# Node one-hots of two tiles per batch made by ScalarE in the summing stage of a graph network kernel

### What does this kernel compute?

```python
def _L0_gnn_ref(u, weights, edge_index):
    row, col = (edge_index[0], edge_index[1])
    diff = u[col] - u[row]
    weighted_diff = weights[:, None] * diff
    return jax.ops.segment_sum(weighted_diff, row, num_segments=u.shape[0])
...
h = jnp.maximum(_layernorm(x, axis=-1), 0.0)
x = x + _L0_gnn_ref(h, edge_weight, edge_index)      # edge_index = (src, dst)
h = jnp.maximum(_layernorm(x, axis=-1), 0.0)
x = x + _L1_gnn_ref(h, ..., src, dst, edge_type_86)
```

### Which lines change?

In each batch VectorE makes the one-hots of all tiles but the last two (19 of 21, 18 of 20); the third run shrinks from 7 tiles to 5 (from 6 to 4). The one-hots of the last two tiles are made by ScalarE with four instructions: the negated node of each slot, the square of (node number - node) for each of the two tiles, and Relu(1 - square) over both, which is 1 where the numbers agree and 0 elsewhere. They go to a buffer of their own (two of them, by turns), one batch ahead. The last run of `add_values` waits for both engines.

```diff
+BY_ACT = 2
+ACT_STEPS = 2 + BY_ACT
...
+        node_minus = in_sort("node_minus", [P, BY_ACT])
+        node_square = in_sort("node_square", [P, BY_ACT, BN])
+        node_hot_act = in_sort("node_hot_act", [P, 2, BY_ACT, BN], BF16)
...
+            def act_hots(k, q):
+
+                k, q = of_batch(k, q)
+                a, e = BATCH[q]
+                act.wait_ge(s_acthot, batches(k, q, ACT_STEPS) + ONE)
+                act.sem_inc(s_agate, 1)
+                nc.scalar.mul(node_minus[:].unsqueeze(2), pays[:, bass.ds(k, 1), e - BY_ACT:e, :].rearrange("p k s j -> p (k s) j")[:, :, 0:1], -1.0).then_inc(s_acthot, 1)
+                act.wait_ge(s_acthot, batches(k, q, ACT_STEPS) + (1 + ONE))
+                act.sem_inc(s_agate, 1)
+                for j in range(BY_ACT):
+                    nc.scalar.activation(node_square[:, j, :], node_no[:], ACT.Square, bias=node_minus[:, j:j + 1]).then_inc(s_acthot, 1)
+                act.wait_ge(s_added, batches(k, q, RUNS) + (FREE - RUNS))
+                act.wait_ge(s_acthot, batches(k, q, ACT_STEPS) + (ACT_STEPS - 1 + ONE))
+                act.sem_inc(s_agate, 1)
+                nc.scalar.activation(node_hot_act[:, q % 2, :, :], node_square[:], ACT.Relu, bias=1.0, scale=-1.0).then_inc(s_acthot, 1)
...
                     if not (last and q + 2 >= BATCHES):
                         values(k, q + 2)
+                    if not (last and q + 1 >= BATCHES):
+                        act_hots(k, q + 1)
                     if q == 2:
                         turned_copy(k)
...
                 values(0, 0)
                 values(0, 1)
+                act_hots(0, 0)
...
                 pe.wait_ge(s_nodehot, batches(k, q, RUNS) + (r + 1 + FREE))
+                if r == RUNS - 1:
+                    pe.wait_ge(s_acthot, batches(k, q, ACT_STEPS) + (ACT_STEPS + ONE))
                 for j in range(r * RUN, min((r + 1) * RUN, e - a)):
-                    ins = nc.tensor.matmul(lap_ps[0:PARTS, 0:BN], value_high[q % 3][:, j, :, 1],
-                                           node_hot[:, r, j - r * RUN, :], start=a + j == 0, stop=a + j == S - 1)
+                    by_act = j - (e - a - BY_ACT)
+                    hots = node_hot[:, r, j - r * RUN, :] if by_act < 0 else node_hot_act[:, q % 2, by_act, :]
+                    ins = nc.tensor.matmul(lap_ps[0:PARTS, 0:BN], value_high[q % 3][:, j, :, 1], hots, start=a + j == 0, stop=a + j == S - 1)
...
-                n = min(RUN, e - a - r * RUN)
+                n = min(RUN, e - a - BY_ACT - r * RUN)
                 nc.vector.tensor_tensor(node_hot[:, r, 0:n, :].rearrange("p s (m c) -> p s m c", c=2),
```

More of the change, by code:

```diff
@@ L453, in gnn_kernel @@
         s_nodes = sem("slot_nodes_copied")
+        s_acthot = sem("act_node_hot_steps")
         s_nodehot = sem("node_hots_ready")
@@ L871, in _ @@
         def _(act):
-            count_from_one(act, s_cast, s_out, s_hT, s_npc, s_zsb, s_r, s_wcopied, s_base, s_kept2, s_lapc, s_lapo, s_cumc, s_dsto)
+            count_from_one(act, s_cast, s_out, s_hT, s_npc, s_zsb, s_r, s_wcopied, s_base, s_kept2, s_lapc, s_lapo, s_cumc, s_dsto, s_acthot)
             def deviation(n):
```

### What does the profiler show before the change?

One profiled execution on the slowest core, in us unless ns is written; L12 is line 12 of the kernel. 1 busy time (PEld: TensorE's weight loads), 2 busy tenths in 40 slices (PEclk: granted clock), 3 DMA queues, 4 the chain that ended last, 5 costly groups with the idle time before them and its releaser, 6 DMA issues.

```text
span 6545.1 us, 157262 instructions
## 1 busy us (share of the span) xinstructions
PE 4284.7 (65%) x60498; PEld 3167.5 (48%) x60498; DVE 4407.5 (67%) x6049; ACT 1542.5 (24%) x6632; POOL 2990.1 (46%) x3158
## 2 busy tenths in 40 slices
PE   1477776888888886666666666666666666666665
PEld 1466665666666664444444444444444444444443
DVE  2899999999999997555445554555445554555444
ACT  2222222666666662000000000000000000000000
POOL 0000000000000002777777777777777777777775
PEclk9688887999999997666666666666666666666666
DMA  4000000222222221100000000000000000000001
GB/s 184 18 5 5 5 5 24 107 110 107 109 109 107 108 109 67 24 14 14 14 14 15 14 14 14 15 14 14 14 14 15 14 14 14 15 14 14 14 14 32
DMA packets 206977, 253.94 MB, mean 39 GB/s; under 512 B 125642, under 2 KB 175771, under 8 KB 204001
## 3 DMA queue, kind: packets, MB, share of 16 engines
q1 hardware_dynamic: 105251, 184.96, 8.2%
q0 software_dynamic: 101680, 68.38, 5.2%
HBM read 218.16 MB, written 34.93 MB: 39 GB/s over the span
## 4 chain that ended last, share of the span: by engine, by line
POOL 41%; DVE 28%; issue 25%; PE 2%; another core or an unknown queue 1%; ACT 1%; DVEq 1%; DMA 1%; POOLq 0%; SPq 0%; ACTq 0%
POOL rows_x L829 41%; DVE node_hot L1728 9%; DVE hot_space L1596 5%; DVE ranks_of L1609 2%; DVE value L1719 2%; DVE value L1712 2%; DVE at_slot L1705 2%; DVE sq_space L1605 1%; DVE sq_space L1587 1%; DVE sq_space L1719 1%; DVE sq_space L1712 1%; DVE rank_now L1612 0%; DVE coef_at L1796 0%; PE bank L1273 0%
## 5 line engine op out<-in xcount | busy, mean ns | idle before, releaser
L829 POOL DMA_INDIRECT rows_x<-h,idx x3125 | 2972.5, 951 | 1005.1 <-issue 993.7
L1273 PE MATMUL bank<-key_rows,ident 125*128 125x512 bf16 x1750 | 916.1, 550 | 687.5 <-DVE at_dst L1752 576.6
L1774 DVE TENSOR_TENSOR pair<-rows_x,bank 128x330 f32<-128x330 f32 x375 | 165.1, 442 | 1760.9 <-PE bank L1287 928.4
L843 POOL MEMSET rows_x<- 128x50 f32 x1 | 0.2, 187 | 2509.1 <-DMA lap_rows<-lap_out 2509.1
L1728 DVE TENSOR_TENSOR node_hot<-node_no,node_now 128x2436 bf16<-128x2436 bf16 (+1 forms) x648 | 910.7, 1406 | 0.0
L1273 PEld LDWEIGHTS bank<-key_rows,ident 125*128 (+1 forms) x1750 | 219.5, 130 | 1374.9 <-DVE at_dst L1752 923.8
L1300 PE MATMUL bank<-coef_at,rows_x 128*32 128x119 f32 x6250 | 367.9, 404 | 711.2 <-DVE coef_at L1796 711.2
L1300 PEld LDWEIGHTS bank<-coef_at,rows_x 128*32 128x32 f32 x6250 | 317.3, 171 | 733.7 <-issue 730.9
L1246 PE MATMUL bank<-node_hot,value 128*99 128x348 bf16 x2988 | 521.7, 315 | 153.2 <-DVE node_hot L1728 153.2
L1752 DVE TENSOR_SCALAR at_type<-bank,part 86x512 bf16<-86x512 f32 x875 | 559.5, 685 | 83.0 <-PE bank L1273 61.1
L1032 ACT COPY z_sb<-bank 128x476 f32<-128x476 f32 x250 | 134.6, 539 | 2031.8 <-PE bank L1300 2031.8
(11 more groups left out here) (201 smaller groups left out, 5620.2 us busy)
## 6 DMA issues: line engine op xcount, KB each, us to landing
at_slot<-slot_rows SPq DMA_DIRECT2D x180, 672.0 KB, 3.7
rows_x<-h,idx POOLq DMA_INDIRECT x3125, 2.3
at_slot<-slot_rows SPq DMA_DIRECT2D x36, 640.0 KB, 3.7
lap_sums<-node_rows POOLq DMA_DIRECT2D x5, 1633.5 KB, 28.1
nei_sums<-node_rows POOLq DMA_DIRECT2D x5, 1584.0 KB, 41.3
h<-hn SPq DMA_DIRECT2D x2, 1568.0 KB, 5.2
u_window<-u_parts SPq DMA_DIRECT2D x125, 24.8 KB, 1.7
windows<-h_parts SPq DMA_DIRECT2D x125, 24.0 KB, 1.7
```

The costliest lines, as they stand in the source:

```text
L829: nc.gpsimd.indirect_dma_start(rows_x[:, i.b, t, 0:F], None, h1_dram, bass.IndirectOffsetOnAxis(ap=idx[:, i.b, t:t + 1], axis=0)).then_inc ...
L1273: nc.tensor.matmul(spread_ps[n % 2][0:rows, 0:e - a], ident16[0:S, i.ds()].broadcast_to([S, rows]), key_rows[0:S, q, a:e], start=True, sto ...
```

### How fast was the old version?

| | |
|---|---|
| median of 3 runs | 6555.8 us (6553.65 to 6557.06) |
| profiled execution | 6547.03 us, its span 6545.1 us |
| busy over the span | PE 65%, VectorE 67%, ScalarE 24%, GpSimd 46% |
| summing stage | about 1133 to 2520 us of the span |
| one stretch of it, 1800 to 2000 us | PE 163.14 us busy, VectorE 200.00, ScalarE 134.39; granted TensorE clock 1.00 |

### What was expected?

VectorE bounded the summing stage at 6.37 us a batch; after the change ScalarE would, at 6.4 to 6.55 us. About 0.1 us more over 216 batches loses 20 us: 6576 us, range 6510 to 6630.

### What happened to the run time?

The edit cost 1.3% of the run time.

The changed kernel takes 6641.18 us (6638.4 to 6652.61, 4 runs) against 6555.59 us: ratio 1.0134, 95% interval 1.0116 to 1.0152. It is 86 us slower.

The account below looks back on a forecast made before the run.

Parts of the forecast that it names:

- VectorE's saving: Summing stage: two tiles fewer in each batch's third node_hot save VectorE 0.36 us a batch, alone 78 us.
- ScalarE's work: ScalarE's whole batch in the summing stage: 6.4 to 6.55 us, a little above the 6.37 us of before.
- ScalarE's old work: ScalarE's unstalled batch before the change: 3.57 us from first value to next copy plus 0.70 us, 4.27 us together.
- the added work: New on ScalarE each batch: negation and its wait, two squares, another wait and Relu, 2.1 to 2.2 us.
- the copies of a bucket: ScalarE's bucket copies, spread over the batches: 0.1 us a batch.
- a square over 348: One of ScalarE's two new squares a batch, sized by the 348-wide copy of 449 ns; both about 0.85 us.
- the step from the next copy of nodes to the next values: Part of ScalarE's unstalled batch before the change, from the copy to the next first value: 0.70 us.
- It then has no idle time left: ScalarE, at 6.4 to 6.55 us a batch, never idles and sets the pace instead of VectorE; 20 us lost.

### Why the change made the kernel slower, and why the prediction missed the size

The main cause is that ScalarE took over the pace of the stage, and that its new work, which stands ahead of its copy of a finished bucket's sum, left TensorE idle long enough for its clock to fall to half. Of the 86 us, about 28 us are ScalarE's longer batch and about 58 us the clock. With 12 unused matmuls put into TensorE's wait and all else as in the change, the kernel took 6582.86 us instead of 6641.18 us; with the copy moved ahead of the one-hots it took 6584.57 us. Both keep the granted clock at 1.00, and both end 28 to 30 us above the 6555 us of before. The prediction was 6576 us, from 6510 to 6630, with a chance of 0.50 that the kernel gets slower: the direction came true, the size did not.

**VectorE's saving: right.** The prediction put the two tiles at 0.36 us a batch, 78 us if nothing else bound the stage. With ScalarE's four instructions left out the kernel took 6477.95 us, 77 us less than before. The saving is there, but in the change VectorE spends it waiting, mostly for values: it is busy 179.79 of 200 us where it was busy 200.00.

**ScalarE's work: right in the sum, in part by luck.** The prediction put ScalarE's old work at 4.27 us a batch, the added work at 2.1 to 2.2 us, and a batch at 6.4 to 6.55 us with 0.1 us for the copies of a bucket, just above the 6.37 us of before, at a cost of 20 us. (Its own terms add up to 6.47 to 6.57 us.) Two misses cancel in it. The added work took 2.34 us, because a square over 348 takes 577 ns and not the 449 ns of a copy, and two take 1.06 us and not 0.85 us. The old work took 4.12 us, because the step from the next copy of nodes to the next values took 0.55 us and not 0.70 us. Together that is 6.46 us without the copies of a bucket; with the sum's copy early a batch took 6.50 us, and 216 x 0.13 us is 28 us. With one tile instead of two ScalarE stayed under VectorE, and the kernel took 6517.22 us, 38 us less than before. The Trainium skill, page "ScalarE: Activation LUTs", section "Rules for kernel authors", budgets about 0.3 us for an activation whose bias is one value per partition read from a tile, and 0.83 ns an element; for a square over 348, which has such a bias, that is an estimate of 0.59 us. The trace agrees (577 ns).

**"It then has no idle time left": here the prediction failed.** It let ScalarE run from batch to batch without a wait, at 6.4 to 6.55 us. In fact ScalarE stood about 2.09 us for picked rows at 28 of the 35 borders between two buckets and about 0.93 us at four more, 62 us in all. A bucket behind such a border took about 40.96 us or 39.75 us, where it took 39.01 us behind the three borders without this wait; that adds up to about 56 us. The copies of a bucket themselves were sized well (0.43 us and 0.22 us busy, about 0.1 us a batch). What was not asked is who waits for them, and what that wait does: TensorE can't begin a bucket's sums before the copy, the copy came behind 2.34 us of new work, and TensorE stood for 2.47 us.

**A late start alone costs nothing that shows.** TensorE has time to catch up at its full clock: 19 sums take 3.02 us. At three early borders of the changed kernel it waited the same 2.47 us, the granted clock stayed at 1.00, and the bucket took 39.01 us, as long as with the copy early (39.02 us). At a later border the clock was 1.00 before the wait and 0.50 behind it (1.2 of 2.4 GHz), the same sums took 5.74 us, the picked rows behind them came 2.7 us later, and this used up the lead that ScalarE's values need. The Trainium skill, page "TensorE: Matmul & The Clock Gate", section "HAM oscillation — how this bites in real kernels", tells of a loop whose waits throttle TensorE anew in every pass. This trace agrees for the most part: the clock fell to 0.50 at 32 of the 35 borders, at the later one told of here for 5.70 us, and the mean over the steady stretch (1400 to 2400 us) fell from 1.00 to 0.92.

**What VectorE's load has to do with it.** With ScalarE's work as in the change and all 21 one-hots still made by VectorE, the kernel took 6600.46 us, 41 us less than the change. The expectation was that it makes no difference. The wait for the copy was 2.11 us there against 2.47 us. The sums behind it took 3.02 us at 16 borders, where a bucket took 39.01 us, and 4.5 to 4.7 us at 19, where it took about 39.75 us, at a mean clock of 0.98. These 19 x 0.74 us and the 28 us of ScalarE's batch make 42 of the 45 us that this kernel lies above the one before. That fits the clock as the cause; why some borders keep it and others lose it was not settled.

### What carries over to other kernels?

When work moves to an engine that was idle a third of the time, add up its whole turn, and then go through what stands behind the new work on that engine and who waits for it: here a copy of 0.43 us that stood behind 2.34 us of new work cost, through TensorE's clock, twice what the work itself did. A wait of TensorE between bursts is to be read together with the granted clock behind it; instructions that release another engine go ahead of work with slack. The size that moves should be the one that keeps the receiving engine under the giving one: one tile gained 38 us where two lost 86 us.

### What was unexpected of the hardware?

- A gap of 2.47 us in TensorE's work, after a stretch in which it was busy 4.59 of 5.80 us at a granted clock of 1.00, was followed by 5.70 us at 0.50. With 12 matmuls (1.93 us) in the gap and 0.69 us of idle left, the clock stayed at 1.00. With all one-hots made by VectorE as well, gaps of 2.10 and 2.11 us were followed by 4.65 us for 19 sums at one border and 3.02 us at another. In the changed kernel itself gaps of about 2.47 us were followed by a clock of 1.00 at three borders and of 0.50, for all or a part of the sums, at 32. So the length of the gap alone did not decide.
- Doing more can be faster: 12 matmuls that nobody reads, once a bucket, made the kernel 58 us faster.
